# Masked queries of a softmax phase: one ACT copy and a POOL expansion, or four biased ACT copies

## What was changed

In L0x too, ACT writes the four masked copies of q itself from PSUM, with the mask as scale and a masked bias (`b_m`, computed once by DVE) as bias. The copy `q_t`, its semaphore and the POOL expansion are gone. L1x keeps its form.

```diff
-    xT, q_t = sb("xT", [P, 2, P]), sb("q", [P, 2, P])
+    xT = sb("xT", [P, 2, P])
...
-        def expand(a):
-            pool.wait_ge(s_q, a + 1)
-            since(pool, s_st, 4 * (a - 3))
-            pool.tensor_tensor(qm[:, a % 4, :, :], q_t[:, a % 2, :].unsqueeze(1).broadcast_to([P, 4, P]),
-                               grow[:, 0, :].unsqueeze(2).broadcast_to([P, 4, P]), ALU.mult).then_inc(s_qm, 1)
...
-            if live(t + 3) and not rt:
-                expand(t + 3)
...
-            since(pe, s_qm if rt else s_q, a)
+            since(pe, s_qm, a)
...
         def copy_q(a):
             act.wait_ge(s_pj, a + 1)
-            since(act, s_qm, a - 1)
-            act.activation(q_t[:, a % 2, :], p_pj[:, P:2 * P], ACT.Identity, bias=b_s[:, 0:1]).then_inc(s_q, 1)
-
-        def copy_q_masked(a):
-            act.wait_ge(s_pj, a + 1)
             since(act, s_st, 4 * (a - 3))
             for j in range(4):
-                mine = act.activation(qm[:, a % 4, j, :], p_pj[:, P:2 * P], ACT.Copy, scale=grow[:, 0, j:j + 1])
+                mask = grow[:, 0, j:j + 1]
+                if biased:
+                    mine = act.activation(qm[:, a % 4, j, :], p_pj[:, P:2 * P], ACT.Identity, scale=mask, bias=b_m[:, j:j + 1])
+                else:
+                    mine = act.activation(qm[:, a % 4, j, :], p_pj[:, P:2 * P], ACT.Copy, scale=mask)
             mine.then_inc(s_qm, 1)
...
+            dve.tensor_tensor(b_m[:, :], grow[:, 0, :], b_s[:, 0:1].broadcast_to([P, 4]), ALU.mult).then_inc(ready, 1)
```

More of the change, by code:

```diff
@@ L190, in softmax_attention @@
     wq_s, wk_s, wv_s, wo_s = (w_s[:, k, :] for k in range(4))
-    b_s, bv_w = sb("b", [P, 3]), sb("bv_wide", [P, P])
+    b_s, b_m, bv_w = sb("b", [P, 3]), sb("b_masked", [P, 4]), sb("bv_wide", [P, P])
     bo_s, bo_all = sb("bo", [P, P]), sb("bo_all", [P, P])
     c_t, xb = sb("c", [P, 4, P]), sb("xb", [P, 2, P])
-    xT, q_t = sb("xT", [P, 2, P]), sb("q", [P, 2, P])
+    xT = sb("xT", [P, 2, P])
     qm, kT = sb("qm", [P, 4, 4, P]), sb("kT", [P, 4, P])
@@ L211, in softmax_attention @@
     s_tr, s_xc, s_pj = sem("x_transposed"), sem("x_copied"), sem("qkv_projected")
-    s_q, s_k, s_v, s_qm = sem("q_ready"), sem("k_ready"), sem("v_ready"), sem("q_masked")
+    s_k, s_v, s_qm = sem("k_ready"), sem("v_ready"), sem("q_masked")
     s_sq, s_mx, s_mt, s_mc = sem("scores_q"), sem("max_ready"), sem("max_transposed"), sem("max_copied")
@@ L218, in softmax_attention @@
     n_consts = 16 * (4 if biased else 3)
-    n_ready = 3 if biased else 2
+    n_first = 3 if biased else 2
+    n_ready = n_first + 1 if biased else 2
     rt = routing
@@ L282, in gpsimd @@
         pool.wait_ge(consts, n_consts)
-        pool.wait_ge(ready, 2)
+        pool.wait_ge(ready, n_first)
         if rt:
@@ L472, in tensor @@
                 pe.wait_ge(blank, 3)
-                pe.wait_ge(ready, 2)
+                pe.wait_ge(ready, n_first)
                 if biased:
@@ L497, in scalar @@
         act.wait_ge(blank, 3)
+        act.wait_ge(ready, n_first)
         def copy_x(a):
@@ L571, in scalar @@
                 exps(t, 3)
-            if live(a) and rt:
-                copy_q_masked(a)
-            elif live(a):
+            if live(a):
                 copy_q(a)
-            if live(a):
                 copy_k(a)
```

## What the kernel has to compute

```python
def _L0_xattn_ref(query, key, value, Wq, bq, Wk, bk, Wv, bv, Wo, bo):
    def proj(x, W, b):
        y = jnp.einsum('bsd,ed->bse', x, W) + b
        return y.reshape(B, S, H, D_K).transpose(0, 2, 1, 3)
    q, k, v = proj(query, Wq, bq), proj(key, Wk, bk), proj(value, Wv, bv)
    scores = jnp.einsum('bhqd,bhkd->bhqk', q, k) / jnp.sqrt(jnp.float32(D_K))
    attn = jax.nn.softmax(scores, axis=-1)
    out = jnp.einsum('bhqk,bhkd->bhqd', attn, v)
    out = out.transpose(0, 2, 1, 3).reshape(B, S, H * D_K)
    return jnp.einsum('bsd,ed->bse', out, Wo) + bo
...
x = _layernorm(x + _L0_attn_ref(x, ...))                   # L0a, linear attention
x = _layernorm(x + _L0_xattn_ref(x, ctx, ctx, ...))        # L0x, first softmax phase
x = _layernorm(x + _L0_ffn_ref(x, ...))                    # L0f
x = _layernorm(x + _L1_attn_ref(x, ...))                   # L1a
x = _layernorm(x + _L1_xattn_ref(ctx, x, ctx, ...))        # L1x, second softmax phase
x = _layernorm(x + _L1_ffn_ref(x, ...))                    # L1f, routed experts
```

## Baseline

| what | value |
|---|---|
| median of 3 runs | 1248.81 us (1245.98 to 1251.99) |
| profiled execution, its own time | 1241.16 us |
| its span in the profile | 1238.5 us |
| busy PE / DVE / ACT / POOL | 1054.0 / 701.4 / 651.5 / 559.1 us |
| mean granted TensorE clock | 0.953 |
| first softmax phase, masked queries written | 160.5 to 322.4 us |
| POOL expansion, 32 times | 1.039 us each |
| ACT copy of q, 32 times | 0.371 us each |

### One profiled run, no edit

One profiled execution on the slowest core, in us unless ns is written; L12 is line 12 of the kernel. 1 busy time (PEld: TensorE's weight loads), 2 busy tenths in 40 slices (PEclk: granted clock), 3 DMA queues, 4 the chain that ended last, 5 costly groups with the idle time before them and its releaser, 6 DMA issues.

```text
span 1238.5 us, 31843 instructions
## 1 busy us (share of the span) xinstructions
PE 1054.0 (85%) x12022; PEld 822.9 (66%) x12053; DVE 701.4 (57%) x2019; ACT 651.5 (53%) x1564; POOL 559.1 (45%) x1011
## 2 busy tenths in 40 slices
PE   5999979899889999999788888788888834999955
PEld 4888856666678888888556555566566523999942
DVE  2777767877645655546556655567888850222213
ACT  3666656677623333333276766587777612444403
POOL 1544435775410000012458765324676672655633
PEclk9999999999999999999899999899999956999978
DMA  8500021000000000000100000031111004131224
GB/s 263 174 3 2 3 63 62 15 13 14 2 16 1 1 1 1 1 1 1 24 1 2 2 2 2 8 121 55 41 45 47 27 25 76 36 68 26 62 89 136
DMA packets 44825, 47.41 MB, mean 38 GB/s; under 512 B 7466, under 2 KB 37957, under 8 KB 43300
## 3 DMA queue, kind: packets, MB, share of 16 engines
q1 hardware_dynamic: 39092, 38.32, 11.1%
q0 software_dynamic: 4864, 6.08, 1.8%
q10 hardware_dynamic: 720, 0.98, 0.2%
HBM read 25.42 MB, written 21.45 MB: 38 GB/s over the span
## 4 chain that ended last, share of the span: by engine, by line
PE 58%; DVE 13%; issue 11%; ACT 8%; POOL 7%; DMA 2%; ACTq 0%; POOLq 0%; SPq 0%; DVEq 0%
PE bank L35 19%; PE bank L1744 6%; PE bank L370 3%; PE bank L1163 3%; DVE L0x_nmax L680 3%; DVE L1x_nmax L680 2%; PE bank L864 2%; PE bank L1184 2%; PE bank L391 2%; PE bank L1445 2%; POOL slots L298 2%; ACT L1a_probs L939 2%; PE bank L860 2%; PE bank L454 2%; PE bank L1193 1%
## 5 line engine op out<-in xcount | busy, mean ns | idle before, releaser
L1691 POOL DMA_INDIRECT pairs<-L1f_yo,L1f_xg x88 | 87.8, 998 | 75.3 <-DVE L1f_yo L1828 50.2
L35 PE MATMUL bank<-L0f_a_high,L0f_h_high 128*128 128x512 f32 x256 | 102.2, 399 | 3.9 <-DVE L0f_a_low L28 3.9
L680 DVE TENSOR_REDUCE L0x_nmax<-bank 128x4 bf16<-128x512 f32 x128 | 81.3, 678 | 36.1 <-PE bank L391 36.1
L35 PE MATMUL bank<-L0f_a_low,L0f_h_high 128*128 128x512 f32 x256 | 100.5, 393 | 0.0
L35 PE MATMUL bank<-L0f_a_high,L0f_h_low 128*128 128x512 f32 x256 | 100.5, 392 | 0.0
L1392 POOL TENSOR_TENSOR L0f_vare<-L0f_mv,C_eps 128x4 f32<-128x4 f32 x8 | 2.2, 276 | 217.1 <-DVE L0f_mv L1552 217.1
L680 DVE TENSOR_REDUCE L1x_nmax<-bank 128x4 bf16<-128x512 f32 x128 | 81.2, 677 | 28.3 <-PE bank L391 28.3
L1744 PEld LDWEIGHTS bank<-L1f_w,L1f_hid 128*120 128x120 f32 x704 | 80.0, 183 | 1.0
L1744 PE MATMUL bank<-L1f_w,L1f_hid 128*120 128x128 f32 x704 | 80.6, 273 | 0.0
L538 ACT ACTIVATE L0x_probs<-bank 128x512 f32<-128x512 f32 x128 | 73.0, 603 | 9.0 <-PE bank L375 8.9
L538 ACT ACTIVATE L1x_probs<-bank 128x512 f32<-128x512 f32 x128 | 73.0, 603 | 8.5 <-PE bank L375 7.7
(11 more groups left out here) (302 smaller groups left out, 3093.6 us busy)
## 6 DMA issues: line engine op xcount, KB each, us to landing
slots<-L0a_void SPq DMA_DIRECT2D x4, 1340.6 KB, 16.8
L1f_xg<-slots SPq DMA_DIRECT2D x8, 670.3 KB, 9.9
pairs<-L0a_zero SPq DMA_DIRECT2D x4, 1024.0 KB, 18.4
L1f_w<-in_e SPq DMA_DIRECT2D x2, 2048.0 KB, 11.1
L1f_ab<-pairs SPq DMA_DIRECT2D x16, 256.0 KB, 3.9
L0x_c<-in_ctx SPq DMA_DIRECT2D x32, 64.0 KB, 1.8
L1x_c<-in_ctx SPq DMA_DIRECT2D x32, 64.0 KB, 2.2
C_xs<-C_xs SPq DMA_DIRECT2D x32, 64.0 KB, 1.8
```

Source lines behind the costliest of these rows:

```text
L35: mm = pe.matmul(out, w.bitcast(F32R), x.bitcast(F32R), start=start and k == 0, stop=stop and k == 2)
L680: dve.tensor_reduce(nmax[:, m % 2, 32 * g:32 * g + 4], bank_of("rows", m, g).rearrange("p (h k) -> p h k", k=P), AX_X, ALU.max, negate=Tru ...
L1691: pool.indirect_dma_start(parts[3], bass.IndirectOffsetOnAxis(ap=at, axis=0), yo[0:TS, e % 2, t, :], None, bounds_check=TOP_K * NB * P - 1 ...
```

## Expected

No engine was taken as full: a loop through ACT, PE, DVE and POOL set the first softmax phase's step of about 5.3 us. Sum: 1248.8 + 0.7 (middle) + 2 (opening) = 1251.5 us, range 1245 to 1259.

## Timing with the edit

Run time went up by 0.71%.

The changed kernel takes 1259.06 us (median of 20 runs, 1251.77 to 1263.91) against 1253.20 us for the kernel before in the same comparison (20 runs, 1238.88 to 1264.13). The ratio is 1.0071, with an interval of 1.0049 to 1.0092. It leaves out runs more than 1.5% above the fastest of their own kernel, which are four of the kernel before (it has the fastest run of all, 1238.88 us) and none of the changed one; the medians, which hold all runs, lie 5.9 us or 0.5% apart. So the change costs 0.5 to 0.7%, and 1259.06 us is just above the top of the range. The three runs known ahead, with 1248.81 us, lay low: the kernel before has a median 4.4 us higher over 20 runs.

The account below looks back on a forecast made before the run.

Parts of the forecast that it names:

- the sum for the opening: First softmax phase's opening four steps, interleaved with linear attention: up to 1.15 us delay each, less POOL's give-back, 2 us.
- The middle steps cost next to nothing: First softmax phase's repeated step: ACT's added 1.15 us just uses up idle time, 0 to 0.1 us over some 15 steps.
- Nothing from POOL: First softmax phase: the POOL expansion stands outside the step's loop, so taking its 1.04 us off brings next to nothing.
- The rival in which POOL: Steps also splitting feed-forward weights, 0.25 us longer for 10 steps, get shorter: 1246 us; faster by over 0.5% had 0.08.
- 2 us in the opening, as delay of PE: Opening four steps: linear attention's normalisation on ACT, for which PE waits 1.32 us, comes later behind the copies; 2 us.
- given back by POOL: Opening four steps: POOL's earlier residual takes an unstated part off the delay of up to 1.15 us each, leaving 2 us.
- The starting value: Whole kernel before the change: 1248.8 us, to which the forecast added its terms.

## Looking back

### Why the prediction was wrong

The main cause: in the opening of the first softmax phase, ACT's masked copies stand ahead of linear attention's last normalisations, for which TensorE waits. In the trace PE waits 2.46 and 1.92 us for two of them, where it waited 1.32 and 0.98. With only the first four batches in the new form the kernel took 1.0077 times the time of before; with only the other 28 in the new form, 0.9995 times; with all 32 in the new form but linear attention's last three normalisations issued ahead of the copies, 1.0024 times; and with the copies of the first three batches written twice, 1.0092 times. The forecast was 1251.5 us, at most 1259, most likely within 0.5% of before; measured were 1259.06 us and a ratio of 1.0071, or 1.0047 by the medians of 20 runs each (1253.20 us before). The step that failed is the sum for the opening: it counted PE's longer waits and put TensorE's clock at nothing.

- **The middle steps cost next to nothing (0 to 1.5 us forecast): right.** Four copies with scale and bias from memory were priced at 1.40 us in place of 0.25, against 1.03 us of idle time on ACT and a little overlap. The trace after has 1.37 us, no idle time left at the normalisation, and still 0.23 us of waiting for PE behind it. From the ninth batch to the last, by ACT's first copy of each batch, the phase took 123.15 us, before 123.17. The Trainium skill, page "ScalarE: Activation LUTs", section "What ACT_TABLE_LOAD costs", says that each operand of one value per partition adds about 93 ns to an activation and that neighbours overlap by about 93 ns. The traces agree on the operands: 0.28 us for a plain copy, 0.37 with a bias, 0.46 with scale and bias. Neighbours overlap by a little more than that, 0.11 to 0.12 us: a copy of 0.37 us is followed 0.25 us after its start, one of 0.46 us 0.35 us after.
- **Nothing from POOL: right.** The rival in which POOL, freed of its expansion, shortens the steps where it also splits the feed-forward weights did not come: those steps stayed at 5.41 and 5.53 us, and POOL only waits longer for DVE there (1.85 us, before 0.84).
- **2 us in the opening, as delay of PE: right as far as it went.** With extra matmuls in PE's waits, in two profiles whose clock stayed at 2.4 GHz, the first two steps of the changed kernel took 2.27 us longer than those of the kernel before, 1.14 us each. Nothing of it was given back by POOL, which the forecast had allowed for.
- **The sum stopped there: wrong.** The forecast added 0.7 us for the middle and 2 us for the opening to 1248.8 us and had no term for TensorE's clock, though it named waits of PE and made them longer, in a stretch where PE was thinly filled (5.92 of the 8 us just ahead). In the profile of the changed kernel the clock stood at 1.2 GHz twice, for 3 us already ahead of the first masked copy, and for 27 us behind PE's first longer wait; with only the first four batches in the new form it was at 2.4 GHz until that wait, fell in it, and stayed down for 27 us. In the profile of before it stayed at 2.4 GHz. First to ninth batch took 36.8 us there and 48.9 us in the changed kernel. But with the old form in the first four batches it also stood at 1.2 GHz, for 34 us, and they took 47.4 us. So an opening at the low clock costs about 10 us, in either kernel, and what the change alters is how often or how long the clock is low. (1 - clock) x 2 x span gives the time at 1.2 GHz: it averages 161 us in the 20 runs of the changed kernel, 160 us in the 10 with only the first four batches changed, and 149 us in 50 runs of the kernel before (151 and 146 us in two sets of 25). Within each of these kernels a us more at 1.2 GHz goes with 0.31 us more of time, so 12 us of it are an estimated 4 us. The direct 2.3 us and these 4 us make up the 6 us between the mean spans of the changed kernel and of the kernel before (1256.3 and 1250.1 us), and between the medians. With extra matmuls in PE's waits the changed kernel went to 0.9999 and the kernel before to 0.9959.
- **The starting value was low.** It was the median of three runs of a kernel whose runs spread over 25 us (1238.88 to 1264.13), and 20 runs have 1253.20. The 2.7 us that were forecast on top of it would have ended near 1256, inside the range.

The Trainium skill, page "TensorE: Matmul & The Clock Gate", section "HAM oscillation — how this bites in real kernels", ties a return to the low clock to waits between groups of matmuls, for transfers in its example, and advises a loop that keeps PE warm, its word for the high clock. The runs agree in kind, with shorter waits, for ACT and DVE: filled waits kept 1.00 in both profiles, and of the six profiles with unfilled waits five had 0.50 in the opening.

What stays open: how often the clock falls in this opening in either kernel. There is one trace per kernel, and the mean clock of a run also holds drops elsewhere; in the profiles of both kernels it is below 1 in later stages too. That the longer wait brings the long drop is seen in two traces and not proven, since the drop also came once with the old waits. The split into 2.3 and 4 us is an estimate. With the extra matmuls the changed kernel still spent 133 us at 1.2 GHz, the kernel before 122 us, and where is not known. What the kernel before would gain from normalisations issued ahead was not measured.

### What to carry to other kernels

Slack has to be read in every stretch where an instruction lands, not only in the repeated step: the same four copies were free in 28 steps and made the whole loss in the first four, because another stage's instruction stood behind them in ACT's order. Where two stages interleave, issue first what the other engines wait for. A longer wait of PE in a thinly filled stretch has two possible prices, the wait itself (2.3 us here) and time at the low clock (an estimated 4 us here). The scatter of the kernel before is a warning: its runs spread over 25 us, with mean clocks from 0.928 to 0.955, so three runs and one fast profile were too little to forecast a change of 6 us.

### What the runs showed of the hardware

- The clock can fall to 1.2 GHz behind a short wait of PE, and need not: in the profile of the changed kernel PE was busy 5.91 of 8 us just ahead of the first drop, and its longest wait there was 1.79 us. The same instructions of PE, the same wait and 5.92 of 8 us went with 2.4 GHz in the profile of before.
- It can stay low while PE shows few gaps: with the old opening restored, PE was busy 24.14 of 28 us at 0.50, as its matmuls take longer at that clock (the output product 0.77 us in place of 0.46). With the normalisations issued ahead of the masked copies, 22.82 of 28 us went with 0.98.
- Useless matmuls can pay: 23 of them in PE's waits made the unchanged kernel faster, ratio 0.9959 (0.9930 to 0.9987).
